# A language-model tower on one core: input projections and the gate's Silu made per tile in the combine, and stored

### What does this kernel compute?

```python
h = h + _L1_attn_ref(_layernorm(h, axis=-1), W_in, conv_w, conv_b, A_log, dt_bias, D, norm_w, W_out)
...
zxbcdt = z_seq @ W_in.T
z = zxbcdt[..., :D_INNER]                                   # 256 columns
xBC = zxbcdt[..., D_INNER:D_INNER + D_INNER + 2 * NGROUPS * D_STATE]   # 384 columns
dt = jax.nn.softplus(zxbcdt[..., -NHEADS:] + dt_bias)
xBC = jax.nn.silu(_causal_dwconv(xBC.transpose(0, 2, 1), conv_w, conv_b).transpose(0, 2, 1))
x, Bm, Cm = xBC[..., :256], xBC[..., 256:320], xBC[..., 320:]
y, _final = _ssd_scan(x * dt, -exp(A_log) * dt, Bm, Cm, CHUNK)
y = y + x * D
rms = jnp.linalg.norm(y, axis=-1, keepdims=True) * D_INNER ** (-0.5)
y = norm_w * (y / (rms + EPS)) * jax.nn.silu(z)
return y @ W_out.T
```

### Which lines change?

In the combine, TensorE now also multiplies each turned tile by W_in, once per row. ScalarE rounds x, B and C and takes the Silu of z, VectorE makes the remainders of both, and a row of 1408 numbers (was 384) goes to sd: both parts of xBC, both parts of silu(z), and the residual. VectorE, ScalarE and the stores run several tiles behind the gathers, and the square root is taken for four tiles at once. In the sequence step, rounded one-hot matmuls pick x, B and C, and silu(z), straight from those rows. VectorE multiplies y by its inverse norm and by silu(z) in one instruction for each half; the residual is added by TensorE into the output's bank, which ScalarE copies. The output projection comes one step later in the pipeline. Some instructions moved within the round (not shown).

```diff
...
+        XBC, WS = CONV, 2 * CONV + 2 * DI + D
+        SR, GRP, LAG = 3, 4, 5
...
-        sd = nc.dram_tensor("sd", [RR, 3 * D], F32, kind="Internal").ap()
+        sd = nc.dram_tensor("sd", [RR, WS], F32, kind="Internal").ap()
...
-            def combine_sp(m, r, valid):
-                k = 4 * m + r
-                if valid(3):
-                    q = (r - 3) % 4
-                    rows = sd.rearrange("(n p) d -> p n d", p=P)[:, bass.ds(k - 3, 1), :]
-                    sp.wait_ge(S["x_slot"], 1)
-                    sp.wait_ge(S["n_lo"], NX + k - 2)
-                    sp.dma_start(rows[:, :, 0:2 * D], xrow_r[:, q:q + 1].rearrange("p a j d -> p a (j d)").bitcast(F32)).then_inc(
-                        S[f"row_st{q}"], 16)
-                    sp.dma_start(rows[:, :, 2 * D:3 * D], h2[:, q:q + 1, :]).then_inc(S[f"row_st{q}"], 16)
-
-            rolling(sp, combine_sp, NTILE, 4, 3)
+            for k in range(NTILE):
+                rows = sd.rearrange("(n p) d -> p n d", p=P)[:, k, :]
+                sp.wait_ge(S["g_lo"], k + 1)
+                sp.dma_start(rows[:, 0:WS - D], srow[:, k % SR, :].bitcast(F32)).then_inc(S[f"row_st{k % 4}"], 16)
+                sp.dma_start(rows[:, WS - D:WS], hrows[:, k, :]).then_inc(S[f"row_st{k % 4}"], 16)
...
-                    wait_past(sp, "k_hg", k - 3)
-                    sp.dma_start(rows_r[:, r:r + 1, :].bitcast(F32), sd.rearrange("(b v) d -> v b d", v=V)[:, bass.ds(k, 1), :]).then_inc(
-                        S[f"ring{r}"], 16)
+                    rows = sd.rearrange("(b v) d -> v b d", v=V)[:, bass.ds(k, 1), :]
+                    wait_past(sp, "k_p", 2 * (k - 1))
+                    sp.dma_start(xb_r[:, r % 2:r % 2 + 1, :].bitcast(F32), rows[:, :, 0:2 * XBC]).then_inc(S[f"xr{r % 2}"], 16)
+                    wait_past(sp, "k_out", k - 3)
+                    sp.dma_start(zh_r[:, r:r + 1, :].bitcast(F32), rows[:, :, 2 * XBC:WS]).then_inc(S[f"ring{r}"], 16)
...
-                if valid(2):
-                    i, s, q = k - 2, (r - 2) % 2, (r - 2) % 4
-                    pool.wait_ge(S["k_yf"], i + 1)
-                    pool.wait_ge(S["k_zs"], i + 1)
-                    wait_past(pool, "k_tr", i)
-                    g.tensor_tensor(gated, y[:, s], zs[:, s], ALU.mult).then_inc(S["k_gt"], 1)
...
+                if k >= 1:
+                    j = k - 1
+                    pe.wait_ge(S["g_cx"], k)
+                    if k == 1:
+                        pe.wait_ge(S["n_sum"], NX)
+                    wait_past(pe, "g_lo", j - 1)
+                    mm(bank[2 + j % 2][:, 0:XBC], xT[:, j * P:k * P], win_T[:, DI:NZX], start=True, stop=True).then_inc(S["g_p"], 1)
+                    wait_past(pe, "g_z", 2 * j - 3)
+                    mm(bank[5 + j % 2][:, 0:DI], xT[:, j * P:k * P], win_T[:, 0:DI], start=True, stop=True).then_inc(S["g_p"], 1)
...
-                    i, s, q = k - 4, (r - 4) % 2, (r - 4) % 4
-                    if valid(3):
-                        pe.wait_ge(S["k_egx"], i + 2)
-                    if isinstance(m, int):
-                        wait_past(pe, "k_fin", i)
-                    for c in range(CH):
-                        last = mm(OUT[:, 2 * P + c * P:2 * P + (c + 1) * P], hot_r[:, q, c * P:(c + 1) * P].bitcast(F32),
-                                  rows_r[:, q, 2 * D:3 * D].bitcast(F32), start=True, stop=True)
-                    last.then_inc(S["k_hg"], 1)
...
+                if valid(5):
+                    i, s, q = k - 5, (r - 5) % 2, (r - 5) % 4
+                    pe.wait_ge(S["k_trc"], i + 1)
+                    wait_past(pe, "k_fin", i)
+                    for c in range(CH):
+                        mm(OUT[:, c * D:(c + 1) * D], hot_r[:, q, c * P:(c + 1) * P].bitcast(F32), zh_r[:, q, 2 * DI:2 * DI + D].bitcast(F32),
+                           start=True, stop=False)
+                        for n in range(2):
+                            last = mm(OUT[:, c * D:(c + 1) * D], gT[:, n, c * P:(c + 1) * P], wout_T[:, n, :], start=False, stop=(n == 1))
+                    last.then_inc(S["k_out"], 1)
...
-                    mm(P_BC[:, 0:T], rows_r[:, q, 0:D], hot_r[:, q, :], start=True, stop=False)
-                    mm(P_BC[:, 0:T], rows_r[:, q, D:2 * D], hot_r[:, q, :], start=False, stop=True)
...
-                        last = mm(P_X[:, c * T:(c + 1) * T], win_T[:, DI + c * P:DI + (c + 1) * P], xpos[:, s, :], start=True, stop=True)
+                        for part in range(2):
+                            last = mm(P_X[:, c * T:(c + 1) * T], xb_r[:, s, part * XBC + c * P:part * XBC + (c + 1) * P], hot_r[:, q, :],
+                                      start=(part == 0), stop=(part == 1))
...
-                    mm(P_BC[:, 0:T], win_T[:, 2 * DI:2 * DI + P], xpos[:, s, :], start=True, stop=True).then_inc(S["k_p"], 1)
+                    for part in range(2):
+                        last = mm(P_BC[:, 0:T], xb_r[:, s, part * XBC + DI:(part + 1) * XBC], hot_r[:, q, :], start=(part == 0), stop=(part == 1))
+                    last.then_inc(S["k_p"], 1)
...
+                if valid(3):
+                    i, s, q = k - 3, (r - 3) % 2, (r - 3) % 4
+                    pe.wait_ge(S[f"ring{q}"], 16 * (m + (r - 3) // 4 + 1 + (NX + 3 - q) // 4))
+                    wait_past(pe, "k_gt", i)
                     for c in range(CH):
-                        last = mm(Z[:, c * DI:(c + 1) * DI], xpos[:, s, c * P:(c + 1) * P], win_T[:, 0:DI], start=True, stop=True)
+                        for part in range(2):
+                            last = mm(Z[:, c * DI:(c + 1) * DI], hot_r[:, q, c * P:(c + 1) * P], zh_r[:, q, part * DI:(part + 1) * DI],
+                                      start=(part == 0), stop=(part == 1))
                     last.then_inc(S["k_z"], 1)
...
-            def combine_act(m, r, valid):
-                k = 4 * m + r
-                if valid(0):
-                    act.wait_ge(S["n_var"], NX + k + 1)
-                    a.activation(g_sd[:, r % 2:r % 2 + 1], g_agg[:, r % 2, 1:2], ACT.Sqrt, bias=eps_ln[:, :]).then_inc(S["n_sd"], 1)
-                if valid(1):
-                    q = (r - 1) % 4
-                    act.wait_ge(S["g_x"], k)
-                    wait_past(act, f"row_st{q}", ROWS_BEFORE[q] + 32 * turn(m, r, 1))
-                    a.copy(xrow_r[:, q, 0, :], x2[:, (r - 1) % 2, :]).then_inc(S["n_hi"], 1)
...
+            for k in range(GRP, NTILE + LAG + 1):
+                g, j, x = (k - 1) // GRP, k - LAG - 1, k - LAG
+                if k % GRP == 0 and k < NTILE or k == NTILE:
+                    e = min((g + 1) * GRP, NTILE)
+                    act.wait_ge(S["n_var"], NX + e)
+                    a.activation(g_sd[:, g * GRP:e], g_agg[:, g * GRP:e, 1], ACT.Sqrt, bias=eps_ln[:, :]).then_inc(S["g_sq"], 1)
+                if j >= 0:
+                    act.wait_ge(S["g_p"], 2 * j + 1)
+                    if j >= SR:
+                        act.wait_ge(S[f"row_st{(j - SR) % 4}"], ROWS_BEFORE[(j - SR) % 4] + 32 * ((j - SR) // 4 + 1))
+                    a.copy(srow[:, j % SR, 0:XBC], bank[2 + j % 2][:, 0:XBC]).then_inc(S["g_hi"], 1)
+                    act.wait_ge(S["g_p"], 2 * j + 2)
+                    wait_past(act, "g_lo", j - 1)
+                    a.activation(silu_z[:, j % 2, :], bank[5 + j % 2][:, 0:DI], ACT.Silu).then_inc(S["g_z"], 1)
+                if 0 <= x < NTILE:
+                    act.wait_ge(S["g_tx"], x + 1)
+                    a.copy(xT[:, x * P:(x + 1) * P], bank[x % 2][:, 0:P]).then_inc(S["g_cx"], 1)
+                if j >= 0:
+                    act.wait_ge(S["g_z"], 2 * j + 1)
+                    a.copy(srow[:, j % SR, 2 * XBC:2 * XBC + DI], silu_z[:, j % 2, :]).then_inc(S["g_z"], 1)
...
-                if valid(4):
-                    i, s, q = k - 4, (r - 4) % 2, (r - 4) % 4
-                    act.wait_ge(S["k_hg"], i + 1)
-                    wait_past(act, "k_fin", i - 1)
-                    a.copy(hsb[:, s].rearrange("p c d -> p (c d)"), OUT[:, 2 * P:4 * P]).then_inc(S["k_hgc"], 1)
...
-                if valid(2):
-                    i, s, q = k - 2, (r - 2) % 2, (r - 2) % 4
-                    act.wait_ge(S["k_z"], i + 1)
-                    wait_past(act, "k_zs", i)
-                    a.activation(tanh_z.rearrange("p c n -> p (c n)"), Z[:, :], ACT.Tanh).then_inc(S["k_zt"], 1)
...
-                    a.copy(xpos[:, s, :], P_BC[:, 0:T]).then_inc(S["k_xg"], 1)
...
+                if valid(4):
+                    i, s, q = k - 4, (r - 4) % 2, (r - 4) % 4
+                    act.wait_ge(S["k_out"], i + 1)
+                    a.copy(h3[:, bass.ds(i * CH * P, CH * P)], OUT[:, 0:CH * D]).then_inc(S["k_fin"], 1)
...
+            dve.wait_ge(S["ld_h"], 16 * 6)
+            for k in range(NTILE + LAG + 2):
+                new, q = k < NTILE, k % 4
+                j, i = k - LAG, k - LAG - 2
+                if new:
+                    dve.wait_ge(S[f"ga{q}"], 32 * (k // 4 + 1 + (NX + 3 - q) // 4))
```

(121 more changed lines are left out.)

154 lines of the change are left out of this document (39 added, 115 removed).

### What does the profiler show before the change?

The page is one execution under the profiler, slowest core; times in us unless marked ns, Lnnn a source line. Parts: engine busy times, 40 slices in busy tenths (PEclk is TensorE's granted clock), DMA queues, the critical chain, the costliest instruction groups (busy, mean ns, idle before and its releaser), DMA issues. The chain is left out here.

```text
span 1109.9 us, 27353 instructions
## 1 busy us (share of the span) xinstructions
PE 956.1 (86%) x6319; PEld 838.0 (76%) x6319; DVE 932.1 (84%) x2599; ACT 699.5 (63%) x2017; POOL 842.0 (76%) x1180
## 2 busy tenths in 40 slices
PE   7894799899523359999999999999999999997998
PEld 4353698888522248899999999999999999996676
DVE  7898467677577759999999999999999999998786
ACT  7642455555322246777777777777777777775886
POOL 5570366676377638999999999999999999996553
PEclk9999999999855559999999999999999999999999
DMA  8223279999534410000000000000000000000244
GB/s 226 61 87 135 74 257 340 324 341 322 169 110 132 133 37 19 18 19 16 18 18 18 18 18 18 18 18 18 18 18 16 18 17 17 18 18 6 76 113 114
DMA packets 89092, 95.33 MB, mean 86 GB/s; under 512 B 9426, under 2 KB 75132, under 8 KB 89052
## 3 DMA queue, kind: packets, MB, share of 16 engines
q1 hardware_dynamic: 84252, 85.05, 23.8%
q0 software_dynamic: 4800, 9.84, 3.7%
HBM read 25.37 MB, written 24.90 MB: 45 GB/s over the span
## 5 line engine op out<-in xcount | busy, mean ns | idle before, releaser
L1517 DVE SCALAR_TENSOR_TENSOR late<-bank,tap_col,late 128x255 f32<-128x255 f32 (+2 forms) x384 | 154.9, 473 | 0.0
L525 POOL DMA_INDIRECT early<-xd,slot_row x82 | 79.2, 966 | 61.0 <-DVE slot_row L1351 42.1
L1507 DVE SCALAR_TENSOR_TENSOR late<-bank,tap_col,late 128x255 f32<-128x255 f32 (+2 forms) x192 | 92.1, 480 | 9.4 <-ACT late L1132 4.8
L525 POOL DMA_INDIRECT early<-yd,pos_u x68 | 64.5, 949 | 30.4 <-issue 15.2
L604 POOL TENSOR_TENSOR late<-late 128x512 f32<-128x512 f32 x64 | 81.7, 1276 | 5.1 <-DVE late L1555 3.4
L1052 ACT ACTIVATE early<-bank,up_w 128x256 f32<-128x256 f32 x164 | 68.6, 473 | 18.4 <-PE bank L749 18.3
L759 PE MATMUL bank<-down_w,early 128*128 128x128 f32 x656 | 79.6, 275 | 0.0
L784 PE MATMUL bank<-ident,early 128*128 128x128 f32 x34 | 15.2, 448 | 71.3 <-ACT xT L1075 56.7
L759 PEld LDWEIGHTS bank<-down_w,early 128*128 128x128 f32 x656 | 76.5, 192 | 0.0
L1124 ACT ACTIVATE late<-bank,bias_col,tap_col 128x256 f32<-128x256 f32 x64 | 36.1, 565 | 63.9 <-PE bank L915 63.8
L616 POOL TENSOR_TENSOR late<-late 128x512 f32<-128x512 f32 x64 | 66.7, 1043 | 8.2 <-DVE late L1484 5.3
(11 more groups left out here) (298 smaller groups left out, 3367.5 us busy)
## 6 DMA issues: line engine op xcount, KB each, us to landing
up_w<-arena SPq DMA_DIRECT2D x41, 514.0 KB
down_w<-arena SPq DMA_DIRECT2D x41, 448.0 KB, 4.6
out<-late SPq DMA_DIRECT2D x32, 256.0 KB, 2.3
rows_r<-sd SPq DMA_DIRECT2D x64, 102.0 KB
yd<-early SPq DMA_DIRECT2D x41, 128.0 KB, 4.2
sd<-up_w SPq DMA_DIRECT2D x34, 128.0 KB
late<-late SPq DMA_DIRECT2D x64, 64.0 KB, 1.9
hd<-down_w SPq DMA_DIRECT2D x16, 136.0 KB
```

The source lines that it names most:

```text
L525: g.indirect_dma_start(out=dst, out_offset=None, in_=src, in_offset=bass.IndirectOffsetOnAxis(ap=rows, axis=0)).then_inc(S[sem], 16)
L1507: v.scalar_tensor_tensor(out=acc[:, s, 2, j:T], in0=P_BC[:, 0:T - j], scalar=tap_col[:, 2, TAPS - 1 - j:TAPS - j], in1=acc[:, s, 2, j:T], ...
L1517: v.scalar_tensor_tensor(out=acc[:, s, n, j:T], in0=P_X[:, n * T:(n + 1) * T - j], scalar=tap_col[:, n, TAPS - 1 - j:TAPS - j], in1=acc[:, ...
```

### How fast was the old version?

| | us |
|---|---|
| median of three executions (lowest to highest) | 1110.35 (1108.62 to 1111.52) |
| the profiled execution, its own time | 1111.62 |
| span of its trace | 1109.9 |
| TensorE busy | 956.1 |
| VectorE busy | 932.1 |
| GpSimd busy | 842.0 |
| ScalarE busy | 699.5 |

### What happened to the run time?

The edit cost 5.5% of the run time.

| | before | after |
|---|---|---|
| median of four executions | 1110.93 us (1108.62 to 1114.91) | 1173.28 us (1164.19 to 1178.74) |
| profiled execution | 1111.62 us | 1164.19 us |
| its span | 1109.9 us | 1162.5 us |

The kernel became slower: the ratio is 1.0549, with a 95% interval of 1.0473 to 1.0625. The kernel before has one execution more here than in the first table. The profiled execution is the quickest of the four, so what follows places 52.6 us of span. The others, 7 to 15 us longer, had a lower mean granted TensorE clock (0.933 to 0.939 against 0.952) and left no trace.

The account below looks back on a forecast made before the run. VectorE was to bound the loop at 8.85 us a step, saving 42 us in 64 steps; the combine was to cost 16 us (9 for tiles, 7 for drain). The net gain of 26 us gave 1084 us, range 1058 to 1106.

Parts of the forecast that it names:

- a loop 42 us shorter: Sequence loop: 8.85 us a step expected, 0.65 us less than about 9.5, or 42 us in 64 steps.
- a combine 16 us longer: Combine: 9 us over 34 tiles at 2.7 us each, and 7 us for the deeper pipeline.
- the bound of the loop: Sequence loop: VectorE saves least, keeps about 8.6 us of work a step and becomes the limit.
- some waits left: Sequence loop: allowance on VectorE's 8.6 us of work, giving the expected 8.85 us a step.
- a deeper pipeline: Combine: it must drain after the last gather, put at 7 us.
- large stores would hold back the gathers: Combine: a tile takes 4 us, plus 53 us with 7 us drain on top; 1128 us; slower 0.08.
- VectorE was called full there: Combine: VectorE, at 14.54 of 20.00 us, gets about 0.5 us more a tile and is full.
- TensorE's busy time: Sequence loop: rounded passes for full-precision ones and no gathering of x save 1.2 us a step, leaving 8.2.
- VectorE's saving: Sequence loop: the 0.68 us Silu product and 0.61 us of scalings go, gating products of 0.85 us come.
- GpSimd's work: Sequence loop: loses its gating multiply, 1.28 us a step, and drops to about 7.7 us.
- the new gating product's cost: Sequence loop: two VectorE gating products of 256 elements, put at 0.85 us a step.
- the combine pays: Combine: a tile goes from about 2.45 to 2.7 us as stores grow from 1.5 to 5.6 KB a row.

### Why the prediction missed

The prediction was 1084 us, between 1058 and 1106, from a loop 42 us shorter and a combine 16 us longer. Measured were 1173.28 us: in the profiled execution the loop became 24 us longer and the combine 31 us. So the loop missed by 66 us and the combine by 15.

**The main cause: the change makes work smaller where waits set the time, and adds a wait.** The step of the prediction that failed is that VectorE, with the most work left, becomes the bound of the loop and sets 8.85 us a step. It read three nearly full engines as three loads, of which the largest that is left sets the step. The loads did shrink between 500 and 950 us: GpSimd to 7.46 us of work a step, TensorE from 9.40 to 9.03, VectorE from 8.95 to 8.81. But the step went from 9.47 to 9.88 us, and VectorE, the supposed bound, was idle for 1.07 us of it, twice the 0.52 us before. Two round trips between the engines, nearly equal in length, held the step, and all that the sum had for them was 0.25 us of "some waits left". One goes from the output projection over the one-hot buffer, the dt matmuls and GpSimd's masks to VectorE and back; it shows as 91.5 us in which GpSimd waits for dt between 500 and 950 us, where it waited 0.5 us before. The change made this wait: the one-hot buffer, once free after the residual's picking, is now held until the output projection, which also comes a step later. The other goes from VectorE through a small transfer of C to TensorE's scores and back; this transfer took 3.4 us to land instead of 1.9. With GpSimd's product freed of its wait for dt the step took 9.84 us, with the row loads of the loop cut to a small part 9.85 us, and with both 9.67 us; the loop stage lost 1.5, 1.2 and 12.9 us. So shortening the pair gives back about half of the 24 us. The rest is open. With both shortened GpSimd still waits 44.5 us for dt, VectorE waits 8.8 us for a tanh of ScalarE, and VectorE works 8.97 us a step, 0.16 more than in the change, about as much as one product grew by, which takes 578 ns instead of 414 beside the freed product of GpSimd. Which of these keeps the step at 9.67 us rather than 9.47 wasn't isolated, and no run removes only the wait for the output projection and leaves the order on TensorE as it is: with the dt matmuls moved ahead of that projection the step took 12.44 us.

**The combine's size was missed, and its cause.** Expected were 2.7 us a tile and 7 us for a deeper pipeline, and as the strongest danger that large stores would hold back the gathers. VectorE was called full there; it was busy for 13.31 of 20.00 us. A tile took 2.95 us, which makes 17 us over the stage, and the first store came 14 us later relative to the first gather than before, twice the 7 us. The bytes were not it: with the stores cut from 278 to 113 GB/s the combine took 127 us, against 122 with the whole ones. What set a tile was a round between two in-order engines. ScalarE made the Silu of one tile before it copied the next transposed tile, for which TensorE waited: 3.13 us at half clock, 1.98 us at full clock, and 4.13 us where two table loads of 1.28 us fell into it. With the copy moved ahead of the Silu, one edit that leaves the rest of the combine alone, the combine took 108.2 to 111.3 us in three kernels; with the order as it was and a plain copy for the Silu, so that no table is loaded, it took 111.5 us. With both, 107.0 us and 2.52 us a tile. TensorE's clock doesn't explain the difference: between 330 and 390 us it was 0.74 in the change and 0.80 both in that kernel and in two with the change's combine order and Silu that took 126 and 127 us. Some 16 us of the 31 are then still there, 3 in the tiles and 13 in the later first store (23.4 us after the first gather, 10.3 before). This delay was read from the trace and not tested. In the change the square root, taken for four tiles at once, starts at 312.3 us (306.2 before), and VectorE normalises the first tile at 316.1, behind the first sum of the sixth (306.8 before). Then come its transposition (316.5), the first projection (319.3) and the first Silu with its table load, and the store starts at 324.0.

**TensorE's busy time fell by 0.37 us a step, not by 1.2.** The exchange of full-precision passes for rounded ones itself saved what was expected and more: the ten full-precision projection passes and the gathering of x sum to 3.4 us a step in the groups before, the ten picking passes to 1.8 us, 0.28 to 0.32 us each. (That a rounded pass of 512 columns takes at most 0.39 us was read off a single row; the other of the pair took 0.48 us on average, before and after.) But other groups grew, the residual's picking from 0.61 to 0.87 us and the output projection from 1.06 to 1.22 us a step, and a sum of groups counts overlapping matmuls twice where busy time counts them once. How the rest of the difference divides wasn't isolated.

**VectorE's saving was over-sized, a little.** About 0.4 us a step was expected, and its groups did lose about 0.4 us in their sum, with the new gating at 0.87 us where 0.85 had been estimated. Its busy time lost only 0.15 us, as its instructions overlap less than before where it waits between them.

**What held:** GpSimd's work (7.46 against 7.7 us), the new gating product's cost, and that the combine pays. The DMA rate was no limit there (281 GB/s, below the 340 of the busiest slices).

The Trainium skill, page "ScalarE: Activation LUTs", section "What ACT_TABLE_LOAD costs", gives about 1283 ns for a table load and 1380 ns more for a drain. The trace has the 1283 ns; the drain isn't seen in the combine, where the load starts 0.01 us after the cast before it and the square root 0.02 us after the load, so a switch cost the 1.28 us of its load alone.

### What carries over to other kernels?

The step of this loop of nearly full engines did not follow the largest load that was left. For such a loop follow each value that comes back to its producer, with its buffers and the instructions queued ahead of it on each in-order engine, and take the longest such round as the step. Where two rounds are equally long, shortening one alone shows next to nothing (1.2 and 1.5 us here, against 12.9 for both), and neither may be called innocent until both have been shortened together. When an operation moves into a pipeline of several engines, place the instruction that feeds the next tile ahead of the one that finishes the present tile, and keep table switches out of that round.

### What did the runs show of the hardware?

- In the combine, TensorE was granted its lower clock (1.2 GHz) in part: 0.78 between 350 and 370 us, where it had been busy for 14.92 of 20.00 us, and the projection to x, B and C, two passes, took 1.65 us at a granted clock of 0.50 and 0.91 us at 1.00. In the loop of the change the granted clock was 1.00. It fell to 0.81 and 0.86 when the output projection was moved behind dt, with TensorE still busy for 379.34 and 377.65 of 450.00 us. Steps then took 13.18 and 12.44 us, and four output matmuls 1.06 us instead of 0.61 at the lower clock, so a reordering was paid for twice, by the wait and by the clock. The Trainium skill, page "TensorE: Matmul & The Clock Gate", section "HAM oscillation — how this bites in real kernels", describes a kernel in which TensorE waits for a transfer after each group of matmuls and starts the next one at the lower clock. These runs agree: with steps of 12.44 us TensorE waited up to 2.3 us at a time for the transfer of C, in the change at most 0.7 us at a time.
- A transfer of C that starts in the same queue as the row loads took 3.4 us to land instead of 1.9 when these loads grew, with the DMA engines busy for only 16% of the time, and 1.9 us again when they were cut (2.6 us where the dt matmuls had been moved as well).
- A VectorE product of 128x256 was lengthened by a GpSimd product of 128x512 that ran at the same time. With GpSimd's product freed of its wait and the loads whole, VectorE's took 0.42 us at 675.95 us, where GpSimd's ended 0.13 us after its start, and 0.70 us at 705.10, where GpSimd's ran until 0.42 us after it. Its mean was 414 ns in the change, 507 ns in that kernel and 578 ns in the one with small loads as well.
